# Expert stage: slot rows and weights in a column per expert, the down weights' low parts on VectorE, small GpSimd products as memsets, and the expert loop written out

### Which function is being tuned?

```python
def attention(k, v, q, ssm_kernel, D, head_dim):          # k = v = ctx, q = layernorm(x); H = 32 heads of 8 rows
    ...
    kv = jnp.einsum('bhil,bhjl->bijhl', k_, v_)
    y = jnp.fft.irfft(jnp.fft.rfft(kv, n=2*L) * jnp.fft.rfft(ssm_kernel, n=2*L), n=2*L)[..., :L]
    out = y + kv * D[None, None, None, :, None]
    out = jnp.einsum('bijhl,bhil->bjhl', out, q_)
    ...
def ffn(x, gate_w, w_gate, w_up, w_down, sw_gate, sw_up, sw_down):   # T = 2048 tokens of 512, E = 16, K = 4, CAP = 256
    scores = jax.nn.softmax(x @ gate_w.T, axis=-1)
    topk_w, topk_i = jax.lax.top_k(scores, K)
    ...                                                   # the first 256 tokens of each expert: buf, wbuf
    xg = xpad[buf]
    gact = jax.nn.silu(jnp.einsum('ech,ehi->eci', xg, w_gate))
    mid = gact * jnp.einsum('ech,ehi->eci', xg, w_up)
    eout = jnp.einsum('eci,eih->ech', mid, w_down) * wbuf[..., None]
    y = jnp.zeros((T + 1, h), x.dtype).at[buf.reshape(-1)].add(eout.reshape(-1, h))[:T]
    shared = jax.nn.silu(x @ sw_gate) * (x @ sw_up) @ sw_down
    return y + shared
x = x + attention(...)
x = x + ffn(layernorm(x), ...)
```

### What was edited?

The slots of each expert are written to columns of their own (slot_rows, slot_wts), so that the copies that keep them for the scatter, and the wait of the decoding for the gather before it, are gone. The subtraction for the low part of the down weights is done by VectorE at the end of its unit and not by GpSimd at the start of its own. GpSimd's one-column products ahead of its indirect DMAs are memsets. ScalarE rounds the down weights after the gathered rows and not at the start of the unit. VectorE's order within a unit is another, and the loop over experts 2 to 13 is written out on all engines but SyncE. In the last unit the down product of expert 14 is done before the second block of expert 15.

```diff
@@ slots and their columns
-        idx_g = [place(f"idx_g{k}", [P, HALVES], int32) for k in range(2)]
-        idx_s = [place(f"idx_s{k}", [P, HALVES], int32) for k in range(2)]
-        wts_g = [place(f"wts_g{k}", [P, HALVES], fp32) for k in range(2)]
-        wts_s = [place(f"wts_s{k}", [P, HALVES], fp32) for k in range(2)]
+        slot_rows = place("slot_rows", [P, E, HALVES], int32)
+        slot_wts = place("slot_wts", [P, E, HALVES], fp32)
...
@@ TensorE
+            def last_unit(e, k):
+                expert_gu(e, k, 0)
+                expert_down(e - 1, 1 - k)
+                expert_gu(e, k, 1)
+                expert_gu(e, k, 2)
+                expert_down(e, k)
...
-            unit(0, 0, False, True, True)
-            unit(1, 1, True, True, True)
-            with pe.Fori(1, E // 2 - 1) as i:
-                unit(2 * i, 0, True, True, True)
-                unit(2 * i + 1, 1, True, True, True)
-            unit(E - 2, 0, True, True, False)
-            unit(E - 1, 1, True, False, False)
-            expert_down(E - 1, 1)
+            unit(0, 0, False, True)
+            for e in range(1, E - 2):
+                unit(e, e % 2, True, True)
+            unit(E - 2, 0, True, False)
+            last_unit(E - 1, 1)
...
@@ ScalarE
-            def unit(e, k, before, next1):
+            def unit(e, k, before):
                 if before:
                     e_round(e - 1, 1 - k, 2)
-                split_d(e, k)
-                if next1 and not (isinstance(e, int) and e == 0):
+                if not (isinstance(e, int) and e == 0):
                     for c in range(LB):
                         split_w(e + 1, 1 - k, c)
...
+                round_rows(e + 1, 1 - k)
+                split_d(e, k)
                 if before:
                     weigh(e - 1, 1 - k)
-                if next1:
-                    e_silu(e, k, 2)
+                e_silu(e, k, 2)
...
@@ GpSimd
                 wait(pool, carried[0], e)
-                pool.tensor_tensor(carrier[:, 0:1], carrier[:, 2:3], carrier[:, 2:3], ALU.mult)\
-                    .then_inc(carried[0], 1)
+                pool.memset(carrier[:, 0:1], 0.0).then_inc(carried[0], 1)
...
-            def low_d(e, k):
-                pool.wait_ge(ed_h, e + 1)
-                wait(pool, e_dn, HALVES * e - HALVES)
-                pool.tensor_tensor(ed[k][:, 0:2, 1, :], raw_d[k][:, 0:2, :], ed[k][:, 0:2, 0, :].bitcast(fp32),
-                                   ALU.subtract)
-                pool.tensor_tensor(ed[k][0:EK[2], 2, 1, :], raw_d[k][0:EK[2], 2, :],
-                                   ed[k][0:EK[2], 2, 0, :].bitcast(fp32), ALU.subtract).then_inc(ed_l, 1)
...
             def unit(e, k, before, next2):
-                low_d(e, k)
                 if next2:
                     gather(e + 2, k)
...
@@ VectorE
-                wait(dve, rows_in[k], 16 * HALVES * ((e - k) // 2) if isinstance(e, int)
-                     else e * (8 * HALVES) - 8 * k * HALVES)
...
-            def keep_slots(e, k):
-                wait(dve, added, 16 * HALVES * (e - 1) if isinstance(e, int) else e * (16 * HALVES) - 16 * HALVES)
-                dve.wait_ge(sl_ok, e + 1)
-                wait(dve, e_ok, HALVES * e - HALVES)
-                dve.tensor_copy(idx_s[k][:], idx_g[k][:])
-                dve.tensor_copy(wts_s[k][:], wts_g[k][:]).then_inc(kept, 1)
...
                 if late:
                     low_w(e + 1, 1 - k, 0)
+                    low_w(e + 1, 1 - k, 1)
                 e_middle(e, k, 0)
-                if late:
-                    low_w(e + 1, 1 - k, 1)
+                low_w(e + 1, 1 - k, 2)
                 e_low(e, k, 0)
-                keep_slots(e, k)
-                e_middle(e, k, 1)
                 if next2:
                     decode(e + 2, k)
+                e_middle(e, k, 1)
+                low_rows(e + 1, 1 - k)
+                low_w(e + 1, 1 - k, 3)
                 e_low(e, k, 1)
-                if next1:
-                    low_w(e + 1, 1 - k, 2)
-                    low_rows(e + 1, 1 - k)
-                    low_w(e + 1, 1 - k, 3)
-                else:
-                    e_middle(e, k, 2)
-                    e_low(e, k, 2)
+                low_d(e, k)
```

More of the change, by code:

```diff
@@ L270, in xattn_moe_kernel @@
         dec = [sem("dec0"), sem("dec1"), sem("dec2")]
-        kept = sem("kept")
         carried = [sem("carried0"), sem("carried1")]
@@ L674, in expert_down, with unit @@
                     last.then_inc(e_dn, 1)
-            def unit(e, k, before, next1, next2):
+            def unit(e, k, before, next2):
                 expert_gu(e, k, 0)
@@ L680, in unit @@
                     slots(e + 2)
-                if next1:
-                    rows_t(e + 1, 1 - k)
-                else:
-                    expert_gu(e, k, 2)
+                rows_t(e + 1, 1 - k)
                 if before:
                     expert_down(e - 1, 1 - k)
-                if next1:
-                    expert_gu(e, k, 2)
+                expert_gu(e, k, 2)
[3 more added lines that the diff above has]
+                expert_gu(e, k, 1)
+                expert_gu(e, k, 2)
+                expert_down(e, k)
             slots(0)
@@ L876, in weigh @@
                     act.wait_ge(xn_out, 16 * TT * NG)
-                act.wait_ge(kept, e + 1)
+                act.wait_ge(sl_ok, e + 1)
                 for h in range(HALVES):
@@ L880, in weigh @@
                     wait(act, added, 16 * HALVES * (e - 1))
-                    act.activation(weighed[k][:, h, :], mb[:, h, :], ACT.Copy, scale=wts_s[k][:, h:h + 1]).then_inc(e_ok, 1)
+                    act.activation(weighed[k][:, h, :], mb[:, h, :], ACT.Copy, scale=slot_wts[:, e, h:h + 1]).then_inc(e_ok, 1)
             def round_rows(e, k):
@@ L912, in unit, with last_unit @@
                 e_round(e, k, 1)
-                if next1:
-                    round_rows(e + 1, 1 - k)
-                else:
-                    e_silu(e, k, 2)
-                    e_round(e, k, 2)
+                round_rows(e + 1, 1 - k)
+                split_d(e, k)
                 if before:
                     weigh(e - 1, 1 - k)
-                if next1:
-                    e_silu(e, k, 2)
+                e_silu(e, k, 2)
+            def last_unit(e, k):
+                e_round(e - 1, 1 - k, 2)
+                split_d(e, k)
+                e_silu(e, k, 0)
+                e_round(e, k, 0)
+                weigh(e - 1, 1 - k)
+                for j in range(1, EJ):
+                    e_silu(e, k, j)
+                    e_round(e, k, j)
+                weigh(e, k)
             for i in range(SJ):
@@ L935, in _ @@
             act.wait_ge(dn_mm, TT * NG)
[L936 to L943, removed]
+            unit(0, 0, False)
+            for e in range(1, E - 2):
+                unit(e, e % 2, True)
+            unit(E - 2, 0, True)
+            last_unit(E - 1, 1)
         @block.gpsimd
@@ L1074, in gather @@
                 wait(pool, carried[0], e)
-                pool.tensor_tensor(carrier[:, 0:1], carrier[:, 2:3], carrier[:, 2:3], ALU.mult)\
-                    .then_inc(carried[0], 1)
+                pool.memset(carrier[:, 0:1], 0.0).then_inc(carried[0], 1)
                 for h in range(HALVES):
                     pool.indirect_dma_start(xg[k][:, h, :], None, xn_dram,
-                                            bass.IndirectOffsetOnAxis(idx_g[k][:, h:h + 1], 0),
+                                            bass.IndirectOffsetOnAxis(slot_rows[:, e, h:h + 1], 0),
                                             bounds_check=T - 1, oob_is_err=False).then_inc(rows_in[k], 16)
@@ L1086, in scatter @@
                 for h in range(HALVES):
[L1087 to L1090, removed]
+                    pool.wait_ge(e_ok, HALVES * e + h + 1)
                     if h == 0:
                         wait(pool, carried[1], e)
-                        pool.tensor_tensor(carrier[:, 1:2], carrier[:, 2:3], carrier[:, 2:3], ALU.mult)\
-                            .then_inc(carried[1], 1)
-                    pool.indirect_dma_start(out_rows, bass.IndirectOffsetOnAxis(idx_s[k][:, h:h + 1], 0),
+                        pool.memset(carrier[:, 1:2], 0.0).then_inc(carried[1], 1)
+                    pool.indirect_dma_start(out_rows, bass.IndirectOffsetOnAxis(slot_rows[:, e, h:h + 1], 0),
                                             weighed[k][:, h, :], None, bounds_check=T - 1, oob_is_err=False,
                                             compute_op=ALU.add).then_inc(added, 16)
-            def low_d(e, k):
-                pool.wait_ge(ed_h, e + 1)
-                wait(pool, e_dn, HALVES * e - HALVES)
-                pool.tensor_tensor(ed[k][:, 0:2, 1, :], raw_d[k][:, 0:2, :], ed[k][:, 0:2, 0, :].bitcast(fp32),
-                                   ALU.subtract)
-                pool.tensor_tensor(ed[k][0:EK[2], 2, 1, :], raw_d[k][0:EK[2], 2, :],
```

(47 more changed lines are left out.)

### What did one profiled run look like?

How to read it: one execution, slowest core, us unless ns; L and a number is a source line. 1 busy time by engine, 2 the same in 40 slices (tenths; PEclk the granted TensorE clock), 3 DMA queues, 4 the chain that set the end, 5 groups by cost and what they waited for, 6 DMA issues and landing times.

```text
span 680.9 us, 14342 instructions
## 1 busy us (share of the span) xinstructions
PE 609.8 (90%) x4487; PEld 566.4 (83%) x4487; DVE 541.8 (80%) x1248; ACT 282.2 (41%) x503; POOL 436.5 (64%) x499
## 2 busy tenths in 40 slices
PE   2856999999999999999999788998989999999990
PEld 2856988989989989899897676888988888888980
DVE  5897978778778597787898588988888888888730
ACT  3424433333424234334332333455556555545630
POOL 4796877766667667666621136477777777776661
PEclk9978999999999999999999898998999999999996
DMA  6563514215124142131210517577667777766434
GB/s 165 183 166 136 186 58 115 76 64 155 64 77 139 44 136 66 62 92 62 81 44 1 186 30 251 187 194 222 195 204 196 223 225 221 205 194 189 105 44 50
DMA packets 50372, 90.12 MB, mean 132 GB/s; under 512 B 3920, under 2 KB 20304, under 8 KB 50336
## 3 DMA queue, kind: packets, MB, share of 16 engines
q1 hardware_dynamic: 43168, 72.89, 34.3%
q0 software_dynamic: 7168, 16.78, 11.8%
HBM read 72.71 MB, written 16.94 MB: 132 GB/s over the span
## 4 chain that ended last, share of the span: by engine, by line
PE 51%; issue 18%; DVE 15%; ACT 7%; POOL 4%; DMA 2%; DVEq 1%; ACTq 0%; SPq 0%; POOLq 0%
PE gu L527 14%; PE yb L464 14%; PE gu L552 7%; PE gu L656 5%; ACT ew L865 4%; PE mb L444 3%; PE mb L671 3%; DVE ew L1473 2%; DVE prod L1187 2%; PE yb L656 2%; DVE prod L1190 2%; DVE mid L1489 1%; DVE xgT L1481 1%; POOL midl L1009 1%; ACT ed L871 1%
## 5 line engine op out<-in xcount | busy, mean ns | idle before, releaser
L464 PE MATMUL yb<-kvh,toep 128*128 128x288 f32 x640 | 139.2, 304 | 10.2 <-DVE prod L1190 8.8
L527 PE MATMUL gu<-xT,sw 128*128 128x256 f32 (+2 forms) x1152 | 142.9, 282 | 4.5 <-issue 3.8
L1187 DVE TENSOR_TENSOR prod<-yb,qT 128x96 f32<-128x96 f32 (+11 forms) x288 | 112.9, 421 | 39.8 <-PE yb L464 38.7
L527 PEld LDWEIGHTS gu<-xT,sw 128*128 128x128 f32 (+2 forms) x1152 | 138.6, 181 | 5.1 <-issue 4.8
L1001 POOL TENSOR_TENSOR kvl<-kv,kvh 128x1152 fp32r<-128x1152 f32 x31 | 83.4, 2690 | 59.8 <-ACT kvh L753 59.7
L464 PEld LDWEIGHTS yb<-kvh,toep 128*128 128x128 f32 x640 | 108.4, 195 | 12.2 <-issue 9.3
L993 POOL TENSOR_TENSOR kv<-kT 128x256 f32 (+3 forms) x248 | 113.3, 496 | 0.0
L1473 DVE TENSOR_TENSOR ew<-raw_w,ew 128x704 fp32r<-128x704 f32 x64 | 108.5, 1700 | 4.6 <-ACT ew L865 4.6
L464 PE MATMUL yb<-kvl,toep 128*128 128x288 f32 x320 | 96.6, 302 | 0.0
L1190 DVE TENSOR_TENSOR prod<-yb,qT 128x96 f32<-128x96 f32 (+10 forms) x252 | 93.9, 392 | 0.0
L753 ACT ACTIVATE kvh<-kv 128x1152 fp32r<-128x1152 f32 x32 | 37.3, 1167 | 91.7 <-POOL kv L993 49.0
(11 more groups left out here) (170 smaller groups left out, 1078.5 us busy)
## 6 DMA issues: line engine op xcount, KB each, us to landing
toep<-toeplitz_taps SPq DMA_DIRECT2D x32, 512.0 KB, 3.6
raw_w<-in_L_ffn_w_gate_dram SPq DMA_DIRECT2D x16, 704.0 KB
raw_w<-in_L_ffn_w_up_dram SPq DMA_DIRECT2D x16, 704.0 KB
raw_d<-in_L_ffn_w_down_dram SPq DMA_DIRECT2D x16, 512.0 KB, 3.9
c_t<-in_ctx_dram SPq DMA_DIRECT2D x16, 256.0 KB, 4.4
x_t<-in_x_dram SPq DMA_DIRECT2D x16, 256.0 KB, 4.7
normalised_tokens<-xn SPq DMA_DIRECT2D x16, 256.0 KB, 3.0
out_dram<-yo SPq DMA_DIRECT2D x16, 256.0 KB, 2.8
```

Source lines behind the costliest of these rows:

```text
L464: last = pe.matmul(yb[:, lb, 0:PW], toep[s][:, a, d:d + P], rhs[:, s, m, :], start=(i == 0), stop=(i == len(steps) - 1))
L527: last = pe.matmul(gu[0:m, i % 2, u * GT:(u + 1) * GT], sw[:, c, a, col:col + m], xT[:, c, b, :], start=(c == 0 and (a, b) == PASSES[0]), ...
L1187: last = dve.tensor_tensor(prod[:, s, lo:hi, d * B:HD * B, d], yb[:, lo:hi, POFF[d]:POFF[d] + w], q[:, lo:hi, 0:w], ALU.mult)
```

### How fast was the old version?

| what | value |
|---|---|
| median of three runs | 683.53 us |
| the profiled execution, its own time | 682.73 us |
| its span in the profile | 680.9 us |
| TensorE matmul (PE) busy | 609.8 us, 90% |
| VectorE (DVE) busy | 541.8 us, 80% |
| ScalarE (ACT) busy | 282.2 us, 41% |
| GpSimd (POOL) busy | 436.5 us, 64% |
| stretch 543 to 572 us: PE, DVE, ACT, POOL busy | 26.90, 25.29, 15.48, 21.34 of 29.00 us |
| granted TensorE clock in that stretch | 1.00 |

### Did it help?

Change in run time: -2.7%.

The kernel after took 665.71 us (median, 664.63 to 666.21) against 684.00 us for the kernel before in the same runs: a ratio of 0.9734, with a 95% interval of 0.9719 to 0.9748, so 2.7% faster. The forecast was 668.3 us.

A forecast was written before the change was run, and what follows sets the result against it. TensorE was taken as nearly full in the expert stage, idle only when VectorE, held by GpSimd, was late. 683.5 - 13.8 (unit boundaries) - 1.5 (last unit) = 668.2 us, put at 668.3 for remaining idle time; range 664.5 to 673.5.

The forecast's parts named there:

- what held VectorE: Expert stage: GpSimd's two subtractions for the down weights hold VectorE up for about 4.0 us in every unit.
- the price on VectorE: Expert units: the 1,536 columns moved from GpSimd cost VectorE about 1.9 us, netting it some 2.1 us per unit.
- TensorE sets the unit: Expert stage: with the idle time gone, TensorE's own work of about 14.4 us sets the length of a unit.
- one to two us ahead of TensorE: Expert units, new order: low parts for the next unit's first product should be ready this long before TensorE gets there.
- I expect the idle time to go almost wholly, and no more than it: TensorE's idle time before each unit's first product goes: 13 unit boundaries at about 1.06 us make 13.8 us.
- the last unit, 1.5 us gained: Kernel's end: moving expert 14's down product forward removes a 3.43 us scatter wait; TensorE then stands about 2 us.
- a few tenths: Expert units: the two copies that go give VectorE a few tenths of a us more per unit.
- The other side: Rival: GpSimd does not cause the 4.88 us, VectorE gets 1.9 us more per unit, about 704 us; slower overall: 0.04.
- Written-out code: Expert loop: code that must be fetched anew in each unit could eat some of the gain; no size given.

### Why was the prediction right, and where it was wrong?

**The main cause.** The kernel gets 18.3 us faster because two parts of the change act together. GpSimd's two subtractions for the down weights held up VectorE in every expert's unit: a 704-column subtraction took 4.88 us beside them and 0.89 us alone. Moving them to VectorE takes the hold away, and the columns per expert take away the wait for a scatter's landing that stood behind it. Built alone on the kernel before, the move made it slower, 726.28 us for 682.72; the columns alone, with the loop written out, took 680.80 us for 683.06; both together took 664.32 us, and the whole change 665.71 us. All that is left of the change (VectorE's and ScalarE's new order, memsets, the last unit's order), taken together, adds nothing to the two that can be measured. While GpSimd's pair was still there it was worth a little: with the pair back on GpSimd and everything else of the change in place the kernel took 676.58 us (ratio 0.9916, 0.9891 to 0.9941), and with the columns and the written-out loop alone 680.80 us (0.9968, 0.9952 to 0.9983). Which part of the rest gives this was not tried.

**Right: what held VectorE.** The forecast read the hold from the long subtraction that ended just after GpSimd's second one. With GpSimd's pair (and ScalarE's rounding ahead of it) put back into the kernel after, two of VectorE's subtractions went from 1.68 to 6.25 us together and the time from 665.71 to 676.58 us. The Trainium skill describes this (SBUF — State Buffer, "Who interferes with whom"): VectorE and GpSimd share one pair of ports as an exclusive lock, and a VectorE instruction with two SBUF inputs contends with a GpSimd instruction that reads SBUF. The traces agree (4.88 us beside GpSimd's pair, 0.89 us alone), and show that VectorE did not get in between GpSimd's two back-to-back instructions either (2.92 and 1.83 us; the subtraction that started 0.05 us behind the first ended 0.8 us after the second).

**Right: the price on VectorE.** 1.9 us were forecast for 1,536 columns, from 0.89 us for 704; they took 1.22 + 0.68 = 1.90 us.

**Right: TensorE sets the unit.** Once VectorE was in time, TensorE was busy for 29.00 of the 29.00 us from 543 to 572 us. The low parts for the next unit's first product were forecast one to two us ahead of TensorE; the last of them ended at 543.14 us, 3.3 us ahead.

**Wrong: "I expect the idle time to go almost wholly, and no more than it", 13.8 us.** The mechanism was right and the term too small: these boundaries gave 17.2 us. TensorE's own work, forecast at about 14.4 us a unit, turned out to be 14.07 us. The forecast took the idle time shown ahead of the first product, 0.91 to 1.22 us, as the price of a boundary. The price is the difference between units with and without the stop, 15.44 - 14.07 = 1.37 us on average, since the products next to a stop take longer in the trace too: before, the unit that began at 541.14 us took 11.38 us to its third block, and the next first product came 4.21 us (2.99 us of block and 1.22 us of idle time) behind that block's start; after, these are 11.23 and 2.84 us. One boundary before had a stop of 1.96 us, and there the clock fell and the 48 products behind it took 7.49 instead of 5.97 us. From the first product of expert 1 to that of expert 14 this made 17.2 us, all of it on the last 12 of the 13 boundaries.

**Wrong: the last unit, 1.5 us gained.** The forecast set a stop of 2 us on TensorE against the scatter's wait of 3.43 us that goes. The wait went and the stop came (1.87 us), but the granted clock fell to 0.54 behind it, and nine products took 3.7 instead of 2.1 us. With the old order of the last unit put back, the kernel took 663.78 us, the same within the intervals. By the traces the new order saves 0.3 us of 24.0, and against the kernel before (23.5 us) it saves nothing. So one term was 3.4 us too small and the other about 1.5 us too large, and the two misses partly cancel in the sum.

**Missed: what the copies were in the way of.** The forecast gave the copies that go "a few tenths" per unit and booked the gain on the move. The copies do take only 0.3 us, but they stood behind a wait for the scatter to land. In the kernel before this wait was over some 0.7 us ahead of them (an estimate from the scatter's median of 5.5 us to landing), because GpSimd's pair held VectorE for 3.9 us meanwhile. With the move alone VectorE stood there for 48.4 us in eight units, most of TensorE's stops grew to 2.9 to 4.9 us, and behind them its clock fell (0.79 over 7.6 us behind one), so that 48 products took 7.3 to 8.6 us for 5.96. That the change took away both was not reasoned out in the forecast, and that the total came out near it is luck in this respect: for the move alone the same reasoning gives 669.7 us (683.5 - 13.8), and the kernel took 726.28 us.

**The other side.** The forecast's way to a slower kernel was that something other than GpSimd held VectorE, about 704 us. No run shows that: with the move and the columns together the long subtraction was gone and the time was 664.32 us. Written-out code showed no cost of fetching: with the loop alone written out the kernel before took 681.89 us for 682.72.

### What carries over to other kernels?

When a profile shows an engine held up, ask which waits behind it are over only because of the hold; a semaphore with no idle time in the profile can be the next bound, so take both away together and try them apart. VectorE instructions several times longer than their likes of the same shape are to be looked up against GpSimd's timeline before anything is reordered. Price a stop on TensorE by the period of units with and without it and not by the idle time shown, and read the granted clock behind it: in the expert stage of these traces it stayed up behind stops of up to 1.64 us, and was lower behind all those of 2.9 us and more.

### What did the runs show of the hardware?

- In the expert stage, stops of TensorE of up to 1.64 us were not followed by a lower clock. Stops of about 1.9 us were in some places (1.87 us: 0.54 for 3.7 us; 1.96 us: 0.78 over the next 7.6 us), and all ten of 2.9 to 4.9 us were (48 products in 7.3 to 8.6 us, 5.96 us at the upper level). At one and the same place, ahead of expert 0, a stop of 1.83 or 1.84 us was followed by a lower clock in five of the eight kernels' traces (0.80 in the kernel after) and by 1.00 in three (the kernel with the old last unit among them): 1.3 us between two traces that nothing in the code explains.
- GpSimd's scatter instruction took 1.6 us when VectorE had no long instruction beside it, and 3.5 to 4.4 us beside the 2.28 us one-hot comparison and VectorE's instructions behind it. The hold works both ways: in the kernel before, a GpSimd product of one column that takes 0.19 us elsewhere started at 541.62 us beside the one-hot comparison, took 1.89 us, and ended at 543.51 us, 0.05 us after the comparison.
- The scatter landed a median of 5.5 us after issue in the kernel before, and 10.0 us after issue in the kernel in which 2.1 MB of weight loads were issued within 1.7 us between the starts of its two halves. No run takes the loads away alone.
